# A gated cross-attention layer: the keys of x taken from raw transposed x beside the context's keys, x loaded in four pieces, and tanh moved to the output stage

### Which function is being tuned?

```python
x = x + tanh(g_xattn) * attention(layernorm(x), ctx)       # x: 256 x 1024, ctx: 256 x 1024 for each core
x = x + tanh(g_ffn) * ffn(layernorm(x))

# attention(latents, context):
hidden = concatenate([context, latents])                   # 512 rows
q = latents @ Wq.T                                         # 16 heads of 96
k = hidden @ Wk.T                                          # 4 key heads of 96
v = hidden @ Wv.T
scores = q @ k / sqrt(96); attn = softmax(scores); out = (attn @ v) @ Wo.T
```

### Which lines change?

x (1 MB) is loaded in four pieces of two chunks (all 256 rows of each) instead of two row tiles, and earlier in the queue. TensorE transposes the raw pieces (`xT`), and they are split into the second half of the same tiles as the context (`cx_hi`, `cx_lo`). The key products then run over 512 columns, the context's and x's, in one bank for each key tile; `kB` is gone. GpSimd sums the eight chunks of Wk; six small products with ones turn that into column sums (`wsumT`). ScalarE spreads shift and rstd over 128 columns, TensorE transposes them (`normT`), and VectorE corrects x's half of each key bank (`fix_keys`) before the keys are split. The normalised x is still made and transposed, for the values and the queries. The keys of chunks 1 and 2 are loaded apart from their values, `keep_busy` is left in one place, and the tanh of the two gates moves from before the queries to step ("o", 6) on ScalarE, its operands now loaded by the sync queue.

```diff
-FILL = {"value_hi": 5, "value_lo": 4, "chunk_1": 5}
+FILL = {"chunk_1": 4}
 TRING = 4
 
 LO_DVE = [U_KV, U_KV + 1, UNITS - 1]
+
+SUM_AFTER = {U_KV + 2: (1, 2), U_KV + 3: (3,), U_KV + 4: (4,), U_KV + 7: (5, 6, 7)}
...
-    for kc in range(KC):
-        s += [("kvA", kc)]
-        s += [("ln1T", 0, half) for half in range(2)] if kc == KC - 2 else []
-    s += [("vB", 0)] + [("kB", t) for t in range(HT)] + [("vB", 1)]
+    s += [("K", 0, "c"), ("K", 0, "x"), ("V", 0)]
+    s += [("K", 1, "cx"), ("xT", 1), ("V", 1), ("K", 2, "cx"), ("V", 2), ("K", 3, "cx"), ("xT", 2), ("V", 3)]
+    s += [("xT", 3), ("K", 4, "cx"), ("V", 4), ("K", 5, "cx"), ("ln1T", 0, 0), ("ln1T", 0, 1), ("V", 5)]
+    s += [("K", 6, "cx"), ("V", 6), ("ln1T", 1, 0), ("ln1T", 1, 1), ("K", 7, "cx"), ("V", 7), ("normT",)]
+    s += [("vB", 0), ("vB", 1)]
...
-RIDERS = {("vB", 0): {4: ("ln1T", 1, 0), 6: ("ln1T", 1, 1)}, ("q", 0, 2): {2 * n + 1: ("max", 0, n // 2, n % 2) for n in range(4)},
+RIDERS = {("K", 0, "c"): {1: ("xT", 0)}, ("vB", 0): {5: ("wsumT",)}, ("q", 0, 2): {2 * n + 1: ("max", 0, n // 2, n % 2) for n in range(4)},
           ("q", 1, 0): {2 * n + 1: ("max", 0, 2 + n // 2, n % 2) for n in range(4)}, ("q", 1, 1): {2: ("maxT", 0)}}
...
+X_PARTS = [(0, 2), (2, 4), (4, 6), (6, 8)]
+X_PART = [n for n, (a, b) in enumerate(X_PARTS) for _ in range(a, b)]
+
+LOAD_HALVES = 3
+SUM_N = 32
+
+TANH_AT = ("o", 6)
...
+            def load_x(n):
+                cols = slice(X_PARTS[n][0] * P, X_PARTS[n][1] * P)
+                sp.dma_start(rows[:, :, cols], x.rearrange("(t p) d -> p t d", p=P)[:, :, cols]).then_inc(x_loaded[n], 16)
+
+            for u in range(LOAD_HALVES):
+                halves = load_halves(u)
+                if u == 0:
+                    next(halves)
+                load_ctx(u)
+                if u % 2 == 0:
+                    load_x(u // 2)
+                for _ in halves:
+                    pass
+            load_ctx(3)
             load_unit(3)
-            load_ctx(3)
+            load_ctx(4)
+            load_x(2)
             load_unit(4)
-            load_x(0)
+            load_x(3)
...
+            def split_raw(n):
+                a, e = X_PARTS[n]
+                b = when_full(act, ("xT", n))
+                copy(cx_hi[:, a:e, 1, :],
+                     bank[b][:, 0:(e - a) * SEQ].rearrange("p (k s) -> p k s", k=e - a)).then_inc(raw_hi, 1)
...
+            def spread_norm(tt):
+
+                one = slice(tt, tt + 1)
+                act.wait_ge(sum_ones_ready, 1)
+                nc.scalar.activation(norm_cols[:, tt, :], zeros[:, :], ACT.Identity, bias=shift[:, one],
+                                     scale=rstd[:, one])
+                nc.scalar.activation(norm_cols[:, TT + tt, :], zeros[:, :], ACT.Identity, bias=rstd[:, one],
+                                     scale=rstd[:, one]).then_inc(norm_cols_ready, 1)
...
-            act.wait_ge(g_loaded, 32)
-            nc.scalar.activation(tg[:, :], tg[:, :], ACT.Tanh).then_inc(tanh_ready, 1)
-            act.preload_act_table_set("natural_log_exp_and_others")
+            for t in range(HT):
+                kv_split(("kA", t), 0)
 
             for s in READ_STEPS:
                 kind = s[0]
                 for u in SPLITS.get(s, ()) if kind != "up" else ():
                     split_w(u)
-                if kind in ("kB", "vB"):
+                if s == TANH_AT:
+
+                    act.wait_ge(g_loaded, 32)
+                    nc.scalar.activation(tg[:, :], tg[:, :], ACT.Tanh).then_inc(tanh_ready, 1)
+                    act.preload_act_table_set("natural_log_exp_and_others")
...
+            def key_sums(u):
+
+                if u > 1:
+                    pool.wait_ge(w_summed, u - 1)
+                before = w_st[:, 0, 0:KW] if u == 1 else w_sum[:, :]
+                nc.gpsimd.tensor_tensor(w_sum[:, :], before, stage_of(u)[:, 0:KW], ALU.add).then_inc(w_summed, 1)
...
+            for tt in range(TT):
+                kv_split(("vA", tt), 0)
+            b = when_full(dve, ("normT",))
+            v_.tensor_copy(norm_rows[:, :, :], bank[b][:, :].rearrange("p (a s) -> p a s", a=2)).then_inc(read[b], 1)
+            b = when_full(dve, ("wsumT",))
+            v_.tensor_copy(key_sum[:, :], bank[b][:, 0:HT * SUM_N].rearrange("p (t n) -> p t n", t=HT)[:, :, 0]).then_inc(read[b], 1)
+            when_read(dve, ("wsumT",))
+            for t in range(HT):
+                fix_keys(t)
...
+            def fix_keys(t):
+
+                b = when_full(dve, ("kA", t))
+                raw = bank[b][:, SEQ:2 * SEQ]
+                link(v_.tensor_tensor(raw, raw, norm_rows[:, 1, :], ALU.mult))
+                v_.scalar_tensor_tensor(raw, norm_rows[:, 0, :], key_sum[:, t:t + 1], raw, ALU.mult,
+                                        ALU.add).then_inc(key_fixed, 1)
...
+            def transpose_raw(n):
+
+                b = when_free(("xT", n))
+                pe.wait_ge(x_loaded[n], 16)
+                a, e = X_PARTS[n]
+                for kc in range(a, e):
+                    for tt in range(TT):
+                        at = ((kc - a) * TT + tt) * P
+                        op = nc.tensor.transpose(bank[b][:, at:at + P], rows[:, tt, kc * P:(kc + 1) * P], ident[:, :])
+                op.then_inc(full[b], 1)
...
+            def transpose_norms():
+
+                pe.wait_ge(norm_cols_ready, TT)
+                b = when_free(("normT",))
+                for k in range(2 * TT):
+                    op = nc.tensor.transpose(bank[b][:, k * P:(k + 1) * P], norm_cols[:, k, :], ident[:, :])
+                op.then_inc(full[b], 1)
...
+            def sum_columns():
+
+                pe.wait_ge(sum_ones_ready, 1)
+                pe.wait_ge(w_sum_ready, 1)
+                b = when_free(("wsumT",))
+                for t in range(HT):
+                    c = slice(t * P, (t + 1) * P)
+                    o = bank[b][:, t * SUM_N:(t + 1) * SUM_N]
+                    mm(o, w_sum_hi[:, c], ones[:, 0:SUM_N], start=True, stop=False)
+                    op = mm(o, w_sum_lo[:, c], ones[:, 0:SUM_N], start=False, stop=True)
+                op.then_inc(full[b], 1)
...
+                if kind == "K":
+
+                    kc, src = s[1:]
+                    first, final = kc == 0, kc == KC - 1
+                    wh, wl = split_slot(True, U_KV + kc), split_slot(False, U_KV + kc)
+                    if kc == 1:
+                        keep_busy(NBANK - 1, FILL["chunk_1"])
+                    half = {"c": slice(0, SEQ), "x": slice(SEQ, 2 * SEQ), "cx": slice(0, 2 * SEQ)}[src]
+                    for part, (wp, cp) in enumerate(((wh, cx_hi), (wh, cx_lo), (wl, cx_hi))):
+                        if part == 0 and "c" in src:
+                            pe.wait_ge(c_hi_done, PART[kc] + 1)
+                            if first:
+                                pe.wait_ge(keys_hi, 1)
+                            elif U_KV + kc in KEYS_FIRST:
+                                pe.wait_ge(key_cols_hi, kc)
+                            else:
+                                pe.wait_ge(w_hi_done, kc + 1)
+                        if part == 0 and "x" in src:
+                            pe.wait_ge(raw_hi, X_PART[kc] + 1)
+                        if part == 1 and "c" in src:
+                            pe.wait_ge(c_ready, PART[kc] + 1)
+                        if part == 1 and "x" in src:
+                            when_read(pe, ("xT", X_PART[kc]))
+                        if part == 2 and U_KV + kc in LO_DVE:
+                            pe.wait_ge(keys_lo, kc + 1)
+                        elif part == 2:
+                            pe.wait_ge(key_cols_lo, kc - 1)
+                        moving = cp[:, kc].rearrange("p a s -> p (a s)")[:, half]
+                        for t in range(HT):
+                            op = mm(bank[BANK["kA", t][0]][:, half], wp[:, t * P:(t + 1) * P], moving,
+                                    start=src == "c" and part == 0, stop=final and part == 2)
+                            if final and part == 2:
+                                op.then_inc(full[BANK["kA", t][0]], 1)
+                        if part in RIDERS.get(s, {}):
+                            transpose_raw(RIDERS[s][part][1])
```

More of the change, by code:

```diff
@@ L190, in bank_plan @@
     for s in STEPS:
-        if s == ("kvA", 0):
-            jobs += [("kA", t) for t in range(HT)] + [("vA", tt) for tt in range(TT)]
+        if s == ("K", 0, "c"):
+            jobs += [("kA", t) for t in range(HT)]
+        elif s == ("V", 0):
+            jobs += [("vA", tt) for tt in range(TT)]
         elif s[0] in ("o", "down") and s[1] == 0:
@@ L198, in bank_plan @@
             jobs += [s[:2]] if s[2] == 0 else []
[L199 removed]
+        elif s[0] not in ("K", "V", "o", "oL", "down", "downL", "osplit", "lat", "logits"):
             jobs += [s]
         jobs += list(RIDERS.get(s, {}).values())
[L202 removed]
+    lanes = {"kA": (0, 1, 2), "vA": (3, 4), "rows": (5, 6), "vB": (7, 3),
```

(201 more changed lines are left out.)

110 lines of the change are left out of this document (53 added, 57 removed).

### What does the profiler show before the change?

The page is one execution under the profiler, slowest core; times in us unless marked ns, Lnnn a source line. Parts: engine busy times, 40 slices in busy tenths (PEclk is TensorE's granted clock), DMA queues, the critical chain, the costliest instruction groups (busy, mean ns, idle before and its releaser), DMA issues.

```text
span 294.3 us, 4302 instructions; the slowest of 8 cores (292.0 to 294.3 us)
## 1 busy us (share of the span) xinstructions
PE 284.8 (97%) x1541; PEld 244.9 (83%) x1541; DVE 176.7 (60%) x340; ACT 173.6 (59%) x286; POOL 207.1 (70%) x117
## 2 busy tenths in 40 slices
PE   7999999999999999999999999999999999999991
PEld 7978999988988988777888878888888888888880
DVE  4355428773584985877462650556765499931565
ACT  4456696467768769897653562556565944436300
POOL 0466085769788799984879406688998999999411
PEclk9999999999999999999999999999999999999997
DMA  6995036540240140453254798489686566765003
GB/s 169 297 325 214 3 72 177 180 126 22 74 143 10 65 143 14 133 152 133 73 181 160 216 320 257 150 181 315 185 253 211 178 195 219 223 218 186 0 19 124
DMA packets 15707, 46.47 MB, mean 158 GB/s; under 512 B 3015, under 2 KB 4295, under 8 KB 15687
## 3 DMA queue, kind: packets, MB, share of 16 engines
q1 hardware_dynamic: 15399, 46.21, 50.4%
q10 hardware_dynamic: 288, 0.00, 0.0%
HBM read 45.12 MB, written 1.08 MB: 157 GB/s over the span
## 4 chain that ended last, share of the span: by engine, by line
PE 77%; ACT 5%; POOL 5%; DMA 4%; DVE 3%; SPq 2%; issue 1%; DVEq 0%; ACTq 0%
PE bank L1154 15%; PE bank L1156 14%; PE bank L1155 14%; PE bank L1160 10%; PE bank L1161 5%; DMA kv_st<-in_w_kv 4%; PE bank L1193 2%; PE bank L1384 2%; PE bank L1398 2%; PE bank L1386 2%; PE bank L1385 2%; PE bank L1399 2%; PE bank L1400 2%; POOL p_lo L772 2%; POOL w_lo L772 2%
## 5 line engine op out<-in xcount | busy, mean ns | idle before, releaser
L772 POOL TENSOR_TENSOR w_lo<-w_st,w_hi 128x1024 fp32r<-128x1024 f32 x55 | 132.7, 2428 | 48.9 <-ACT w_hi L573 48.8
L573 ACT ACTIVATE w_hi<-w_st 128x1024 fp32r<-128x1024 f32 x56 | 58.5, 1053 | 18.9 <-PE bank L1156 15.1
L1160 PE MATMUL bank<-x_parts,w_hi 128*128 128x512 f32 x128 | 45.3, 399 | 0.0
L1161 PE MATMUL bank<-x_parts,w_lo 128*128 128x256 f32 x128 | 35.9, 281 | 0.0
L772 POOL TENSOR_TENSOR p_lo<-t,p_hi 128x512 fp32r<-128x512 f32 x24 | 30.7, 1296 | 4.4 <-ACT p_hi L710 4.3
L1160 PEld LDWEIGHTS bank<-x_parts,w_hi 128*128 128x128 f32 x128 | 24.1, 188 | 6.0
L1154 PE MATMUL bank<-x_parts,w_hi 128*128 128x256 f32 x96 | 27.4, 286 | 0.2 <-DVE k_lo L906 0.2
L1155 PE MATMUL bank<-x_parts,w_hi 128*128 128x256 f32 x96 | 27.1, 282 | 0.0
L1156 PE MATMUL bank<-x_parts,w_lo 128*128 128x256 f32 x96 | 27.1, 282 | 0.0
L999 DVE TENSOR_REDUCE row_max<-bank 128x1 f32<-128x512 f32 x32 | 21.6, 689 | 8.6 <-PE bank L1193 8.2
L1154 PE MATMUL bank<-w_hi,h_hi 128*128 128x512 f32 x64 | 25.0, 391 | 0.0
(11 more groups left out here) (189 smaller groups left out, 714.1 us busy)
## 6 DMA issues: line engine op xcount, KB each, us to landing
w_st<-in_w_down SPq DMA_DIRECT2D x20, 512.0 KB, 4.7
w_st<-in_w_up SPq DMA_DIRECT2D x16, 512.0 KB, 5.0
w_st<-in_w_q SPq DMA_DIRECT2D x12, 512.0 KB, 4.4
w_st<-in_w_o SPq DMA_DIRECT2D x12, 512.0 KB, 3.4
gate_bc<-gate_dram SPq DMA_DIRECT2D x8, 512.0 KB, 7.8
w_st<-in_w_fc SPq DMA_DIRECT2D x4, 512.0 KB, 4.2
kv_st<-in_w_kv SPq DMA_DIRECT2D x4, 384.0 KB, 12.1
w_st<-in_w_kv SPq DMA_DIRECT2D x3, 384.0 KB, 7.5
```

What stands on the lines that cost most here:

```text
L573: copy = lambda o, i_: nc.scalar.activation(o, i_, ACT.Copy)
L772: return nc.gpsimd.tensor_tensor(out_, x32, hi.bitcast(F32), ALU.subtract)
L1160: mm(bank_.rearrange("p (a s) -> p a s", a=2), w, parts, start=first, stop=False)
L1161: return mm(bank_[:, 0:SEQ], wl, parts[:, 0, :], start=False, stop=final)
```

### How fast was the old version?

| | before |
|---|---|
| median of three | 295.65 us |
| profiled execution | 296.27 us |
| its span, slowest core | 294.3 us (cores 292.0 to 294.3) |
| PE (matmul) busy | 284.8 us, 97% of the span |
| DVE busy | 176.7 us, 60% |
| ACT busy | 173.6 us, 59% |
| POOL busy | 207.1 us, 70% |
| chain of work that ended last | PE 77%, ACT 5%, POOL 5%, DMA 4%, DVE 3% |
| DMA | 46.47 MB, mean 158 GB/s |

### What happened to the run time?

Change in run time: +1.1%.

The changed kernel takes 298.79 us (298.7 to 298.99, four executions) against 295.67 us: ratio 1.0107, 95% interval 1.0089 to 1.0124, slower by 3.1 us. The forecast was 294.9 us.

The account below looks back on a forecast made before the run. TensorE was taken as the bound where the change acts: +3.3 us of added work and -4.0 us of regained waits sum to -0.7 us, giving 294.9 us, with a range of 293.6 to 297.0 us.

Parts of the forecast that it names:

- of 23.4 us between 4.6 and 28 us, 5.6 were counted as lost, and 1.6 of them would stay: TensorE's opening: moved x key products give each arriving chunk half as much work again, so it waits less: -4.0 us.
- +3.3 us of added work on TensorE: Sixteen transposes of raw x and four of the norms, 2.6 us, plus six small weight-sum products, about 0.7 us.
- the sum: On TensorE, added work of +3.3 us and regained waits of -4.0 us give -0.7 us.
- the strongest way to the other side: Early x delays weights in a nearly full DMA stretch; 2 us come back against 3.3 added: 297.0 us; slower: 0.26.
- correcting and splitting all keys late is hidden: ScalarE and VectorE do this while TensorE does x's values and the first queries; it should be hidden.
- the tanh fits into 3.19 us: Tanh with two table loads (1.28 us each) fits ScalarE's idle time before the last o_hi; gains almost nothing.

### Why was the prediction wrong?

**The main cause.** The time before was 295.67 us, after 298.79 us, ratio 1.0107. The main cause is that TensorE, which works in order, waits early for the load of x's first piece (256 KB). With that wait taken away, the load and the same amount of work left in (the transposes read other data), the ratio was 1.0029 (1.0010 to 1.0048): about 0.8%, 2.3 of the 3.1 us (1.5 to 3.1 by the two intervals), is that wait with what it brings. On the slowest core the piece landed 6.8 us after its issue, TensorE stood still for 2.69 us, and its next products ran at about half the rate. The metric takes the slowest of eight cores, and in each execution the slowest ended 3.3 to 4.3 us behind the best. On cores where the piece came in time the span was 293.6 to 294.2 us, no longer than on the slowest core of before (294.3), but longer than on the seven others (292.0 to 293.2).

**Step: of 23.4 us between 4.6 and 28 us, 5.6 were counted as lost, and 1.6 of them would stay, "mostly in chunk 0" (-4.0 us).** This failed, and it is the step that turned the sign. I read the loss of one core as waits that more work for each chunk would fill. Behind chunk 0 that held: TensorE needed 35.1 us from chunk 1 to the first query, against 36.4 on the slowest core before, although it had some 0.9 us more to do there (2.0 us of transposes and small products, less 1.05 us of chunk 0's x products). But on the other cores that stretch had lasted 34.2 to 35.3 us, so there was little to regain; it was one core's loss. In chunk 0 nothing was regained: from the first product at 4.64 us to chunk 1 it took 4.9 us on that core before, and 9.0 us on the slowest after, 5.7 on the best. Its x products stand in line behind a load, four transposes and a split, before anything else may run. Even with the wait for the load taken away only some 1.4 us came back, not 4.0, by an estimate: that kernel was 0.9 us slower with 2.3 us of work added (next step). By this estimate, and within rounding, the 3.1 us are 2.3 of work, less 1.4 regained, and 2.3 for the wait.

**Step: +3.3 us of added work on TensorE (twenty transposes, six small products).** Too large by 1.0 us. A transpose was priced by the recorded busy time of eight (1.04 us), but from start to start they took 0.79 us; in the changed kernel four took 0.35 us, so twenty 1.8 us, and the six small products 0.58 us (42.83 to 43.41), 2.3 us in all. With the wait gone the kernel was 0.3% slower, 0.9 us: that is what these leave after the warm-up transposes that the change removed and the waits that it filled. It lies ahead of chunk 1, which started at 9.85 to 11.48 us there and at 8.77 to 9.64 us before. So the sum would have had the wrong sign even without the late load.

**Step: the strongest way to the other side: x, needed early, delays the weights, chunks 0 and 1 wait as before, only 2 us come back and the time is 297.0 us.** It named the right place, but not the right wait: on the slowest core TensorE waited for x itself, not for weights. The measured time lies above this and above the range (both 297.0). It left out two things: that the piece's arrival differs by 3.4 us between cores, and that TensorE slows down after a gap. With sixteen transposes that nobody reads ahead of the piece, the kernel took 1.0054 times the time before instead of 1.0107. So the slow products were worth up to half of the loss; in the trace they cost 0.8 to 1.3 us on three of the four late cores. On core 0 the granted clock shows them, in these stretches of one microsecond (the third figure from the right):

```profile
8.00:9.00 1.00, 0.67 (x7) 0.46 (x5) 0.00 (x0) 0.66 (x2) 0.00 (x0) 1.00 0.97 224
9.00:10.00 1.00, 1.00 (x4) 0.74 (x5) 0.96 (x2) 0.66 (x3) 0.00 (x0) 0.61 1.04 220
10.00:11.00 1.00, 1.00 (x5) 1.00 (x6) 0.98 (x3) 0.97 (x3) 0.00 (x0) 0.50 0.74 230
11.00:12.00 1.00, 1.00 (x6) 1.00 (x5) 1.00 (x3) 0.38 (x2) 0.00 (x0) 0.50 1.04 348
```

TensorE had idled 1.53 us there before 7.65 us and 0.33 us before 8.99. On core 4, the slowest, the clock was 0.50 from 9 to 11 us, behind its gap of 2.69 us. At 0.50 it runs at 1.2 GHz, the lower of its two levels. The Trainium skill, "TensorE: Matmul & The Clock Gate", Part 1 (The HAM clock gate), says of this gate that "the default state is throttled, and activity releases the throttle". The trace agrees: 0.50 behind the gap, and on core 1, which had no such gap, 1.00 in every microsecond of that opening. The warm-up transposes of the kernel before stood in its gaps, I had counted them as loss, and the change took out ten of the fourteen between the first product and chunk 1. That they kept the clock up before is argued from this; no run put them back alone.

**Step: correcting and splitting all keys late is hidden.** Right: the time from chunk 1 to the first query is the same 35.1 us on all cores, and the first query products follow the values without a wait (48.53, 48.70 us on the slowest core), where before they waited 0.25 us for a key split.

**Step: the tanh fits into 3.19 us.** Right: its two table loads ran from 151.59 to 154.38 us, and the next split still waited 0.38 us for VectorE.

What stays open: why the same transfer, in the same place of the queue, lands so differently on different cores. No run here varied that. The kernel that took x's first piece out of the opening altogether made a wait of its own by its order on ScalarE (2.60 us; ratio 1.0174), so whether the change could pay in another order was not found.

### What carries over to other kernels?

In the opening of a kernel, do not give an engine that works in order a step behind a load whose arrival varies, if other work could stand there; read the arrival on all cores, as the slowest one sets the time. A loss read on the slowest core is not the kernel's: ask whether the others have it, for only what they share can be regained. Before waits are filled or warm-up work is dropped, look at what the clock does behind the longest gap that remains.

### What did the runs show of the hardware?

- x's first piece (256 KB, third in the queue, issued at 1.65 us) landed 3.4 to 6.8 us after its issue on the eight cores of one execution, and up to 7.7 us in another. Before, the third transfer (192 KB) took 3.5 to 5.1 us.
- The rate of TensorE and the recorded clock need not agree: on core 7, behind a gap of 1.02 us, the third of these groups (three products of 256 columns each) started 0.80 us after the second, where core 1 took 0.46, while the granted clock is shown as 1.00 throughout. On core 1 too the first three products, at 4.64 us, were busy for 0.99 us, against 0.62 for the same ones later, with 1.00 shown. Core 7:

```profile
9.09 1.01 PE L1411 MATMUL bank<-cx_hi,kvw_hi 128*128 128x256 f32 x3
9.89 1.00 PE L1411 MATMUL bank<-cx_lo,kvw_hi 128*128 128x256 f32 x3
10.69 0.61 PE L1411 MATMUL bank<-cx_hi,kvw_lo 128*128 128x256 f32 x3
```
- Not every gap is followed by slow products. On core 2 of the changed kernel (a gap of 0.96 us) and on core 4 of its other profiled execution (1.20 us) none came, and from the transposes of x to chunk 1 they took the 4.39 us of core 1.
